# Constants of two stages prepared beside the patch stage, image in whole rows, gate/up products of the routed tiles split into rounded parts, last transfers in 96 + 6 partitions

### What is the reference?

```python
h = _L0_tok_ref(x, tok_W, tok_b, alpha_w, alpha_a)      # 16x16 patches, image and weights quantised
h = concatenate([h, txt], axis=1)
h = h + _L0_attn_ref(_layernorm(h), ...)                # spiking attention, batch norm folded to thresholds
h = h + _L0_ffn_ref(_layernorm(h), phi, scale, ...)     # dispatch: phin = scale * phi / |phi|, 32 experts, combine
h = h + _L1_attn_ref(_layernorm(h), ...)                # attention with decay
h = h + _L1_ffn_ref(_layernorm(h), w_router, ...)       # routed mixture
...
    def _swiglu(xf, wg, wu, wd):
        return jax.nn.silu(xf @ wg.T) * (xf @ wu.T) @ wd.T
    # top 2 of 8 experts per token, 384 hidden, and one shared expert for all
```

### What does the change do?

Four parts. (1) The identity, the attention weights and their batch-norm parameters, and phi with its column norms, are loaded and worked on during the patch stage; the norms go through DRAM once, and phi is scaled by GpSimd and split in two rounded parts inside the spiking stage. Buffers lie in the room of a later tensor. (2) The image is loaded in whole rows of 84 values, on two queues, and quantised one channel at a time. (3) The gate and up weights and the token rows are held as a rounded part and a remainder of it. Gate takes five matmuls of 128 rows, and up another five: for the first 128 of the 192 input values, rounded by rounded, rounded row by remainder of the weight, and remainder of the row by rounded weight (remainder by remainder is left out); for the last 64, whose two weight parts lie one above the other in 128 rows, one with the rounded row and one with its remainder. The turned weights go from a stage buffer to their place by a transfer; the split is done beside the shared expert. (4) Transfers of 102 partitions at the end become 96 and 6, and the order of pairs in DRAM is such that a partition's rows lie together. The core of the diff:

```diff
+        def load_img(eng, c, pys):
+            for py in pys:
+                eng.dma_start(img[py:B * 5:5, c, :, :].rearrange("p i w -> p (i w)"),
+                              t["x"][:, c, PATCH * py:PATCH * py + PATCH, :].rearrange("b i w -> b (i w)")).then_inc(img_in[c], 16)
...
+            sp.dma_start(w[:, :, :], t["tok_W"].rearrange("(c o) i a b -> o c (i a b)", o=DC)).then_inc(s["consts_in"], 16)
             sp.dma_start(ident[:, :], t["ident"]).then_inc(s["consts_in"], 16)
-            sp.dma_start(w[:, :, :], t["tok_W"].rearrange("(c o) i a b -> o c (i a b)", o=DC)).then_inc(s["consts_in"], 16)
             sp.dma_start(alpha[:, 0:1], row_bc(t["tok_alpha_a"], 128)).then_inc(s["consts_in"], 16)
             sp.dma_start(alpha[:, 1:2], row_bc(t["tok_alpha_w"], 128)).then_inc(s["consts_in"], 16)
-            sp.dma_start(bias[:, :], row_bc(t["tok_b"], 128)).then_inc(s["consts_in"], 16)
-            for c in range(3):
-                for py in range(5):
-                    sp.dma_start(img[py:B * 5:5, c, :, :],
-                                 t["x"][:, c, PATCH * py:PATCH * py + PATCH, 0:80]).then_inc(s["img_in"], 16)
+            load_img(sp, 1, range(5))
+            load_img(sp, 2, range(2))
+            sp.dma_start(bias[:, :], row_bc(t["tok_b"], 128)).then_inc(s["bias_in"], 16)
+            sp.dma_start(wrow[:, :, :], t["attn_W"].rearrange("l (c o) d -> o (l c) d", o=DC)).then_inc(s["wrow_in"], 16)
+            of = t["ffn_phi"].rearrange("d e s -> d (e s)")
+            sp.dma_start(phi[:, 0, :], of[0:128, :]).then_inc(s["phi_in"], 16)
+            for half in range(2):
+                sp.dma_start(phi[64 * half:64 * half + 64, 1, :], of[128:D, :]).then_inc(s["phi_in"], 16)
+            sp.dma_start(scale[:, :], row_bc(t["ffn_scale"], 128)).then_inc(s["phi_in"], 16)
             sp.dma_start(t["h_dram"][:, NPATCH:N, :], t["txt"]).then_inc(s["txt_copied"], 16)
...
+            for n, p in enumerate(t["attn_params"]):
+                pool.dma_start(prm_c[:, n, :], p.rearrange("l (c o) -> o (l c)", o=DC), allow_slow_non_contiguous=True).then_inc(s["spk_in"], 16)
+            pool.dma_start(pre.heads_mask[:, :], t["heads_mask"]).then_inc(s["spk_in"], 16)
...
+            pool.wait_ge(s["spk_in"], 6 * 16)
+            nc.gpsimd.tensor_scalar(prm_c[:, 4, :], prm_c[:, 4, :], LN_EPS, None, ALU.add).then_inc(s["var_ready"], 1)
+            pool.wait_ge(s["phi_in"], 4 * 16)
+            nc.gpsimd.tensor_tensor(sq[:, :, :], phi[:, :, :], phi[:, :, :], ALU.mult).then_inc(s["sq_ready"], 1)
+            pool.wait_ge(s["wrow_in"], 16)
+            pool.wait_ge(s["inv_ready"], 1)
+            nc.gpsimd.tensor_tensor(wrow[:, :, :], wrow[:, :, :],
+                                    inv_c[:, :].unsqueeze(2).to_broadcast([DC, 8, D]), ALU.mult).then_inc(s["wrow_ready"], 1)
...
-            dve.wait_ge(s["img_in"], 16 * 15)
-            quantise(img[:, :, :, :].rearrange("p c i (x j) -> p (c i) x j", j=PATCH),
-                     imgq[:, :, :, :].rearrange("p x r j -> p r x j"), ralpha[0:80, 0:1], s["img_q"])
+            for c in range(3):
+                dve.wait_ge(img_in[c], 16 * 5)
+                quantise(img[:, c, :, 0:80].rearrange("p i (x j) -> p i x j", j=PATCH),
+                         imgq[:, :, PATCH * c:PATCH * c + PATCH, :].rearrange("p x i j -> p i x j"), ralpha[0:80, 0:1], s["img_q"])
...
+            dve.wait_ge(s["root"], 1)
+            thr_c = pre.thr_c
+            ch.link(nc.vector.reciprocal(inv_c[:, :], prm_c[:, 4, :]))
+            nc.vector.tensor_tensor(inv_c[:, :], inv_c[:, :], prm_c[:, 1, :], ALU.mult).then_inc(s["inv_ready"], 1)
...
-            pe.wait_ge(s["img_q"], 1)
             for k in range(KC):
+                pe.wait_ge(s["img_q"], k // 2 + 1)
...
+            pe.wait_ge(s["ones_ready"], 1)
+            pe.wait_ge(s["sq_ready"], 1)
+            for g in range(NG):
+                for c in range(2):
+                    rows = D_ROWS[c]
+                    mm = nc.tensor.matmul(psum[:, 7, g:g + 1], sq[0:rows, c, 128 * g:128 * g + 128], ones[0:rows, 0:1],
+                                          start=(c == 0), stop=(c == 1))
+            mm.then_inc(s["norm_ps"], 1)
...
             for k in range(KC):
                 act.wait_ge(s["turned"], k + 1)
                 nc.scalar.copy(wT[:, k, :], turn_ps[k % 2][:, 0:D]).then_inc(s["evacuated"], 1)
+            act.wait_ge(s["var_ready"], 1)
+            nc.scalar.activation(prm_c[:, 4, :], prm_c[:, 4, :], ACT.Sqrt).then_inc(s["root"], 1)
...
+            act.wait_ge(s["norm2"], 1)
+            nc.scalar.activation(norm[:, :], norm[:, :], ACT.Sqrt).then_inc(s["norm_root"], 1)
...
-            sp.dma_start(ident[:, :], t["ident"]).then_inc(s["consts_in"], 16)
-            sp.dma_start(heads_mask[:, :], t["heads_mask"]).then_inc(s["consts_in"], 16)
-            sp.dma_start(wrow[:, :, :], t["attn_W"].rearrange("l (c o) d -> o (l c) d", o=DC)).then_inc(s["consts_in"], 16)
-            for n, p in enumerate(t["attn_params"]):
-                sp.dma_start(prm_c[:, n, :], p.rearrange("l (c o) -> o (l c)", o=DC), allow_slow_non_contiguous=True).then_inc(s["consts_in"], 16)
...
             factor(0)
             factor(1)
+            pool.dma_start(t["x2_dram"].rearrange("b n d -> (b n d)")[0:SLOTS].rearrange("(g p) -> p g", p=128), pre.norm[:, :],
+                           allow_slow_non_contiguous=True).then_inc(s["norm_out"], 16)
+            pool.wait_ge(s["norm_out"], 16)
+            pool.dma_start(phi_norm[:, :], row_bc(t["x2_dram"].rearrange("b n d -> (b n d)")[0:SLOTS], 128)).then_inc(s["norm_in"], 16)
+            pool.wait_ge(s["norm_in"], 16)
+            nc.gpsimd.tensor_tensor(phi[:, :, :], phi[:, :, :], phi_norm[:, :].unsqueeze(1).to_broadcast([128, 2, SLOTS]),
+                                    ALU.mult).then_inc(s["phi_scaled"], 1)
             with pool.Fori(0, TURNS - 2) as i:
                 factor(i + 2)
                 norm(i)
...
-            dve.wait_ge(s["consts_in"], 8 * 16)
-
-            nc.vector.tensor_scalar(prm_c[:, 4, :], prm_c[:, 4, :], LN_EPS, None, ALU.add).then_inc(s["var_ready"], 1)
-            dve.wait_ge(s["root"], 1)
-            ch.link(nc.vector.reciprocal(inv_c[:, :], prm_c[:, 4, :]))
-            ch.link(nc.vector.tensor_tensor(inv_c[:, :], inv_c[:, :], prm_c[:, 1, :], ALU.mult))
...
+            dve.wait_ge(s["phi_hi"], 1)
+            nc.vector.tensor_tensor(phins[:, 1, :], phi[:, 0, :], phins[:, 0, :].bitcast(FP32), ALU.subtract).then_inc(s["phi_rest"], 1)
+            nc.vector.tensor_tensor(phins[64:128, 2, :], phi[64:128, 1, :], phins[64:128, 2, :].bitcast(FP32),
+                                    ALU.subtract).then_inc(s["phi_rest"], 1)
...
+            act.wait_ge(s["phi_scaled"], 1)
+            nc.scalar.copy(phins[:, 0:3:2, :], phi[:, :, :]).then_inc(s["phi_hi"], 1)
...
-            phi = t["ffn_phi"].rearrange("d e s -> d (e s)")
-            sp.dma_start(phin[:, 0, :], phi[0:128, :]).then_inc(s["consts_in"], 16)
-            for half in range(2):
...
-            dve.wait_ge(s["consts_in"], 80)
-            nc.vector.tensor_tensor(sq, phin[:, :, :], phin[:, :, :], ALU.mult).then_inc(s["sq_ready"], 1)
-            dve.wait_ge(s["norm_ps"], 1)
...
-            nc.vector.tensor_scalar(nrm, psum[:, 0:2, :].rearrange("p a b -> p (a b)"), 1e-24, None, ALU.max).then_inc(s["norm2"], 1)
-            dve.wait_ge(s["root"], 1)
-            ch.link(nc.vector.reciprocal(nrm, nrm))
-            ch.link(nc.vector.tensor_scalar(nrm, nrm, scale[:, :], None, ALU.mult))
-            ch.link(nc.vector.tensor_tensor(phin[:, :, :], phin[:, :, :], nrm.unsqueeze(1).to_broadcast([128, 2, SLOTS]), ALU.mult))
-            nc.vector.tensor_copy(phins[:, 0:3:2, :], phin[:, :, :]).then_inc(s["phin_hi"], 1)
-            dve.wait_ge(s["phin_hi"], 1)
-            nc.vector.tensor_tensor(phins[:, 1, :], phin[:, 0, :], phins[:, 0, :].bitcast(FP32), ALU.subtract).then_inc(s["phin_ready"], 1)
-            nc.vector.tensor_tensor(phins[64:128, 2, :], phin[64:128, 1, :], phins[64:128, 2, :].bitcast(FP32),
-                                    ALU.subtract).then_inc(s["phin_ready"], 1)
...
-            pe.wait_ge(s["ones_ready"], 1)
-            pe.wait_ge(s["sq_ready"], 1)
-            for k in range(2):
-                for c in range(2):
-                    rows = D_ROWS[c]
-                    mm = nc.tensor.matmul(psum[:, k, :], ones[0:rows, :], sq[0:rows, c, k * HALF:k * HALF + HALF],
-                                          start=(c == 0), stop=(c == 1))
-            mm.then_inc(s["norm_ps"], 1)
-            pe.wait_ge(s["phin_ready"], 2)
...
 
 
-def soft_mixture(nc, t, psum):
+def first_layer(nc, t, psum):
 
     with nc.sbuf_tensor("slotsT", [128, 2, E0, B, S0], FP32) as slotsT:
-        dispatch(nc, t, psum, slotsT)
+        with ExitStack() as ctx:
+            room = slotsT[:, :, :, :, :].rearrange("p c e b s -> p (c e b s)")
+            pre = prepared(nc, ctx, room)
```

(135 more changed lines are left out.)

163 lines of the change are left out of this document (83 added, 80 removed).

### What did one profiled run look like?

One profiled execution on the slowest core, in us unless ns is written; L12 is line 12 of the kernel. 1 busy time (PEld: TensorE's weight loads), 2 busy tenths in 40 slices (PEclk: granted clock), 3 DMA queues, 4 the chain that ended last, 5 costly groups with the idle time before them and its releaser, 6 DMA issues. The chain is left out here.

```text
span 2063.8 us, 26962 instructions
## 1 busy us (share of the span) xinstructions
PE 1726.0 (84%) x8490; PEld 1310.1 (63%) x8490; DVE 867.2 (42%) x1878; ACT 623.1 (30%) x1061; POOL 355.8 (17%) x534
## 2 busy tenths in 40 slices
PE   2994599996999999996888289999999857899990
PEld 2552334335999999996787257777777754666660
DVE  3573755532323232220333566766666335222222
ACT  1010244434444444440122234443434111122220
POOL 0110111110111111111100122222112004522220
PEclk9895789987999999998998668888987858999995
DMA  4122344424343434334885600000000001111113
GB/s 107 51 76 68 35 55 66 70 48 118 118 142 111 145 110 144 116 123 120 236 264 155 166 8 20 24 23 23 19 15 26 8 6 32 50 38 42 45 35 110
DMA packets 218059, 163.50 MB, mean 79 GB/s; under 512 B 52543, under 2 KB 205259, under 8 KB 217952
## 3 DMA queue, kind: packets, MB, share of 16 engines
q1 hardware_dynamic: 195004, 131.54, 25.2%
q0 software_dynamic: 11424, 20.23, 3.0%
q10 hardware_dynamic: 11556, 10.78, 1.6%
HBM read 112.92 MB, written 50.00 MB: 79 GB/s over the span
## 5 line engine op out<-in xcount | busy, mean ns | idle before, releaser
L1088 PE MATMUL banks<-exp_w,exp_hT 128*128 128x192 f32 x1536 | 254.6, 326 | 0.0
L1088 PEld LDWEIGHTS banks<-exp_w,exp_hT 128*128 128x128 f32 x1536 | 251.1, 190 | 2.4
L1076 PE MATMUL banks<-exp_sls,exp_w1s 128*128 128x512 f32 x960 | 232.1, 400 | 14.3 <-DVE exp_sls L1039 14.3
L1076 PEld LDWEIGHTS banks<-exp_sls,exp_w1s 128*128 128x128 f32 x960 | 182.7, 191 | 51.6 <-issue 15.0
L1025 ACT ACTIVATE exp_hT<-banks,exp_b1T 128x512 f32<-128x512 f32 x192 | 132.1, 688 | 260.9 <-PE banks L1076 260.9
L1035 DVE TENSOR_TENSOR exp_w1s<-exp_w,exp_w1s 128x768 fp32r<-128x768 f32 x32 | 30.7, 958 | 290.3 <-ACT exp_w1s L1015 290.3
L1001 POOL DMA_DIRECT2D eo_dram<-exp_eo x128 | 70.7, 553 | 434.8 <-DVE exp_eo L1049 424.2
L2704 PE MATMUL banks<-ff_wguT,moe_xsT 96*128 x368 | 132.7, 504 | 14.2 <-ACT moe_xsT L2593 14.0
L1301 PE MATMUL banks<-cmb_eo,cmb_cw 128*128 128x192 f32 x512 | 98.0, 343 | 19.0 <-DMA cmb_h<-h_dram 19.0
L2704 PEld LDWEIGHTS banks<-ff_wguT,moe_xsT 96*128 96x128 f32 x368 | 67.1, 192 | 62.6 <-issue 26.8
L2193 PE MATMUL banks<-dec_xrT,dec_w 96*128 96x153 f32 x512 | 96.6, 342 | 3.8 <-DVE dec_hid L1875 3.3
(11 more groups left out here) (381 smaller groups left out, 2893.8 us busy)
## 6 DMA issues: line engine op xcount, KB each, us to landing
exp_w<-in_L_ffn_w_dram SPq DMA_DIRECT2D x32, 576.0 KB, 4.3
exp_w<-in_L_ffn_w_dram SPq DMA_DIRECT2D x32, 384.0 KB, 6.1
exp_w<-in_L_ffn_w_dram SPq DMA_DIRECT2D x64, 192.0 KB, 6.7
eo_dram<-exp_eo POOLq DMA_DIRECT2D x128, 96.0 KB
cmb_eo<-eo_dram SPq DMA_DIRECT2D x16, 768.0 KB, 6.5
cmb_cw<-cwT_dram SPq DMA_DIRECT2D x16, 612.0 KB, 5.1
cwT_dram<-dsp_cwT SPq DMA_DIRECT2D x16, 512.0 KB, 5.0
cwT_dram<-dec_blank SPq DMA_DIRECT2D x1, 4508.0 KB, 20.0
```

The costliest lines, as they stand in the source:

```text
L1076: mm = nc.tensor.matmul(psum[:, j, :], w1s[:, wp, 128 * j:128 * j + 128], sls[:, xp, c, :], start=(n == 0), stop=(n == len(parts) - 1))
L1088: mm = nc.tensor.matmul(psum[:, 6 + n, a * D:a * D + D], hT[:, u, j, at:at + 128], w2[:, u, j, :], start=(j == 0), stop=(j == HJ - 1))
```

### How fast was the old version?

| | us |
|---|---|
| median of 3 runs | 2065.55 (2057.69 to 2066.79) |
| profiled execution | 2065.66 |
| its span | 2063.8 |
| TensorE busy | 1726.0 (84%) |
| VectorE busy | 867.2 (42%) |
| ScalarE busy | 623.1 (30%) |
| GpSimd busy | 355.8 (17%) |
| DRAM traffic | 79 GB/s mean |

### What was expected?

Five places each had their own bound, such as TensorE in the routed tiles and transfers in combine. Savings of 38 + 19 + 14 + 10 less costs of 7 and 2 made 72 us off: 1993 us, range 1968 to 2022.

### Faster or slower?

New time over old: 0.963, so faster.

The changed kernel took 1991.22 us (median of 4 runs, 1970.71 to 1995.09) against 2063.86 us: ratio 0.963, 95% interval 0.956 to 0.970. The profiled execution took 1992.67 us with a span of 1991.0 us.

The account below looks back on a forecast made before the run.

Parts of the forecast that it names:

- dispatch with its work in the spiking stage: Head of the dispatch stage: 13 of TensorE's 18.0 us wait for phi go; scaling phi in the spiking stage costs 3 back.
- combine: Combine stage, DMA engines already 0.87 busy: storing and loading turned gate and up weights adds a fifth of traffic, 7 us more.
- the start: Patch stage: 4 us off the wait for the quantised image, 12 off the thresholds' wait, 2 back; 14 us off.
- the tail: Last transfers and sums: split as 96 + 6 partitions they use all sixteen DMA engines instead of six; 19 us off.
- the tiles: 46 routed tiles: ten rounded products take 1.9 to 2.0 us per tile instead of 2.9; about 38 us off.
- the rounding: Beside the shared expert: rounding the weights there adds 2 us.
- the strongest way to a slower kernel: Tiles gain nothing, combine turns transfer-bound at 3 us more per batch, tail not spread: 2085 us; chance of slower 0.02.
- the 2 us charged for work moved into the patch stage: Patch stage: the work moved into it costs back about 2 us of what the shorter TensorE waits save.
- The slowest case of the prediction: Whole kernel: rounded products gain nothing, combine costs 3 us more per batch, tail not spread; 2085 us, slower at 0.02.

### Why was the prediction right, and where its terms were not?

The total was forecast at 1993 us and came to 1991.2. That it came so close is luck. Of the forecast terms, dispatch with its work in the spiking stage gained 19 us more than counted, while combine cost 8 us more than counted, the start gained 4.5 less, the tail 3, the tiles 2, and the rounding cost 2 more; together 71.6 us against 72. The remaining stages changed too, by up to 10 us each and without a forecast, and cancelled to 1 us.

*Tiles, 38 us off forecast.* The main cause of the measured outcome: gate and up in ten rounded products instead of four float32 ones took 35.9 us off the tiles, 221.4 to 185.5 us. Ten products take 2.01 us per tile, forecast 1.9 to 2.0 from the experts' rounded products of 512 columns. With the float32 products put back alone the tiles took 222.3 us. The wait for VectorE's remainder, which the strongest way to a slower kernel counted on, did not arise: the three products that need no remainder run first and cover it. The Trainium skill, "FP8 and Floating Point Precision", section "TensorE Precision Notes", says that a true float32 product takes four passes through the array. The trace agrees in direction: before, a float32 product of 384 columns took 0.71 us (2.84 us for four), after, a rounded one 0.20 us (2.01 for ten), 3.5 times less.

*Tail, 19 us off forecast.* It was 16.0 us, 43.3 to 27.3. The mechanism was right, the size a little high: with all engines in use the DMA share is 0.83 of the stretch, but the rate rises only from 130 to 207 GB/s. With the transfers of 102 partitions put back alone, the new order of pairs kept, the end took 43.5 us at a share of 0.35. That is near six of sixteen engines. The Trainium skill, "DMA: Bandwidth & Descriptors", section "Why a DMA increments its semaphore by 16 and not by 1", says that the number of engines is the largest one up to 16 that divides the slowest dimension of both sides. By that rule 96 partitions use sixteen and 102 use six. The trace agrees, with 0.37 before and 0.35 in the experiment, where 6/16 is 0.375.

*Start, 14 us off forecast.* It was 9.5 us, with the thresholds' product at 35.8 us instead of 45.3. The two waits it was worked out from fell by more than the 16 us forecast: for the quantised image 9.5 to 3.9 us, for the thresholds 15.5 to 1.8. The mis-sized term is the 2 us charged for work moved into the patch stage; it came to about 10. TensorE's first product starts 1.5 us later (11.9 us instead of 10.4), and the norms of phi are sixteen products of one column there, which take 8.25 us, as long as the four former products of 512 columns (8.05 us). Both ran at half of the full clock, as their weight loads of 0.31 us tell. Part of this time was free: with the preparation of phi put back into dispatch, the thresholds' product came at 32.1 us, and in the four kernels with the norms in the patch stage at 33.1 to 35.9. Whole image rows, quantising by channel and the earlier constants were not tried one by one; that they shortened the two waits rests on the two traces.

*Dispatch, 13 us off and 3 back in the spiking stage: the step that failed.* I took TensorE's one wait of 18.0 us for phi as the price of its preparation. That wait is only the last one: ahead of it TensorE had waited for phi's loads and squares and had been busy for 8.05 us with the norms' products. The whole head of the stage, from its start to its first logits, was 34.4 us and is 5.3 now, 29.1 us off. With the preparation of phi put back alone, the head took 34.0 us again. The 3 us forecast back in the spiking stage do not show either: without any work on phi that stage took 151.0 us, the same as with it. But kernels with identical instructions there took 143.1 to 151.7 us, and 3 us can hide in that.

*Combine, 7 us longer forecast: too little by half.* It was 15.2 us, 185.1 to 200.3. The mechanism was right, the size was not, and nothing was counted for the end of the stage. The DMA engines were busy for 0.78 of the time between first and last product and are for 0.86 now, and the added transfer of the turned weights delays the loads of token rows that TensorE waits for. With that transfer left out, and against a kernel with it at nearly the same clock, the stretch from first to last product was 9.3 us shorter, and the stretch behind it, where the last transfer must land before the stage may close, 3.3 us. TensorE's idle time between first and last product was 26.7 to 29.3 us in the three traces with the transfer and 18.4 to 19.7 us in the three without it. The doubled loads cost under 1 us. With the transfer, combine took 200.3, 208.7 and 205.3 us in three traces, so a single pair of traces gives its price only to within some us.

*Rounding beside the shared expert, 2 us longer forecast.* It was 3.7 us. The scatters of token rows by GpSimd set the start of the tiles. From the first to the last of them it took 69.4 us before and 73.0 after. The kernel with float32 products, which rounds nothing here, took 69.6 us for the scatters and 132.8 us for the stage, as before; the other three kernels with the rounding took 72.5 to 73.1 us for the scatters. The slowest scatter took 1.8 to 1.9 us in every kernel with the rounding and 1.2 in the two without. So the rounded form costs this; that it is the new work of VectorE and ScalarE beside the scatters was not tried alone.

*What was not in the forecast at all.* The spiking stage was 8.0 us longer, dispatch behind its head 10.3 us shorter. With identical instructions in both stages, the kernel with float32 products took 143.1 and 237.2 us. In the second and third 30 us from the thresholds on, the granted clock was 0.77 and 1.00 in the kernel before, 0.73 and 0.89 in the changed one, 0.94 and 1.00 in that run (1.00 is 2.4 GHz, 0.50 is 1.2 GHz). So the clock goes with the difference, and instructions are not needed to explain it. What decides the clock stays open. Four of the five kernels with the change took 151 to 152 us there, and the one trace of before is too few to say whether the change makes the longer time more frequent. It also stays open whether dispatch's 253.5 us before, above the 237 to 246 us of every kernel with the change, is only clock.

The slowest case of the prediction was added up wrongly: with tiles and tail unchanged and 48 us more in combine, its own other terms (14 and 10 off, 2 on) give about 2092 us, not 2085. It did not come near. Ten weight loads and the wait for the remainder did not fill the 2.9 us of a tile's products, and combine grew by 15.2 us, about 1 us per batch and not 3.

### What carries over to other kernels?

A wait in the profile names only the last link of a preparation; its price is the time from the start of the stage to the first real product, less what other loads need there anyway (5.3 of 34.4 us here), and that is to be measured from the timeline. Work moved beside another stage is paid where its last instruction ends that stage: sixteen tiny products were TensorE's last work of the patch stage, and the landing of one transfer ended combine. Transfers of 102 partitions kept 0.35 to 0.37 of the DMA engines busy, and cut into 96 and 6 partitions 0.80 to 0.84; here that was 16 of 43 us. So look at the partition count of a transfer and not only at its bytes.

### What did the runs show of the hardware?

- A float32 product of one column with its own weight load took 0.52 us where the weight loads took 0.31 us, their time at half of the full clock (8.25 us for sixteen, in 32 records); one of 512 columns took 2.0 us at that clock. Four times as many narrow products therefore cost the same. The same sixteen took 8.25, 8.25, 7.04 and 6.22 us in four traces, and the fastest had weight loads down to 0.18 us.
- Where a trace's clock records begin late (34.7 to 69.7 us here), the clock ahead of them is printed as 1.00. The time of a weight load tells it instead: for four-byte loads of 128 columns about 0.19 us at the full clock, about 0.31 at half.
- VectorE's reciprocal of 128x1024 values took 6.55 us, where a multiplication of the same size by a scalar took 0.75 us. On eight columns it took 0.20 us.
- The same 2642 matmul records of the attention took 493.0, 506.4 and 509.2 to 512.0 us in six traces, at mean granted clocks of 0.85, 0.82 and 0.81 to 0.82. Single totals of the changed kernel differ by over 20 us (1970.71 to 1995.09), with a mean clock of 0.894 in the fastest run and 0.885 in the slowest; stretches between fixed instructions, with TensorE's busy time beside them, tell more.
